# A cross-interaction tower: bf16 halves of the row numbers, six more fields of tile 1 read by matmul instead of by gather, the context product moved forward, and every tile turned behind the first chunk of a group

**Trace summary.** The page is one execution under the profiler, slowest core; times in us unless marked ns, Lnnn a source line. Parts: engine busy times, 40 slices in busy tenths (PEclk is TensorE's granted clock), DMA queues, the critical chain, the costliest instruction groups (busy, mean ns, idle before and its releaser), DMA issues.

```text
span 258.0 us, 5034 instructions
## 1 busy us (share of the span) xinstructions
PE 237.0 (92%) x2072; PEld 215.8 (84%) x2072; DVE 141.3 (55%) x267; ACT 81.9 (32%) x144; POOL 131.5 (51%) x140
## 2 busy tenths in 40 slices
PE   3907999899987999999999999999999999999996
PEld 3807966587977989998989899999898999999795
DVE  6789851557962387662644784453478744343100
ACT  2472083312344322314524231163243221122303
POOL 6787877777777777777777777760000000000000
PEclk9975986999995999999999999999999999999999
DMA  6489000477740477773017777600277672000000
GB/s 181 107 288 356 9 5 8 155 219 226 238 132 9 128 225 212 220 202 99 10 33 217 215 219 215 186 10 1 78 228 246 216 222 59 0 3 0 3 0 0
DMA packets 22697, 33.39 MB, mean 129 GB/s; under 512 B 5096, under 2 KB 9211, under 8 KB 22548
## 3 DMA queue, kind: packets, MB, share of 16 engines
q1 hardware_dynamic: 18452, 32.00, 38.3%
q0 software_dynamic: 4224, 1.09, 4.3%
HBM read 6.95 MB, written 0.00 MB: 27 GB/s over the span
## 4 chain that ended last, share of the span: by engine, by line
PE 67%; POOL 20%; issue 6%; DMA 3%; ACT 3%; ACTq 0%
PE bank L814 33%; POOL emb L400 20%; PE bank L850 15%; PE bank L838 8%; PE bank L799 2%; PE bank L867 2%; DMA emb<-in_tbl,ids 2%; PE bank L822 2%; PE bank L859 1%; ACT ext L421 1%; PE bank L860 1%; DMA ids<-in_ids 1%; PE bank L1005 1%; PE bank L874 1%; ACT z_sb L256 0%
## 5 line engine op out<-in xcount | busy, mean ns | idle before, releaser
L400 POOL DMA_INDIRECT emb<-in_tbl,ids x132 | 130.2, 987 | 41.3 <-issue 39.9
L814 PE MATMUL bank<-wr,right 117*128 117x128 f32 x768 | 96.6, 279 | 0.4 <-DVE right L599 0.2
L814 PEld LDWEIGHTS bank<-wr,right 117*128 117x128 f32 x768 | 90.6, 194 | 3.6 <-issue 2.1
L599 DVE TENSOR_TENSOR right<-right,bank 117x1024 f32<-117x1024 f32 x47 | 57.0, 1213 | 11.6 <-DMA right<-turned 11.6
L850 PE MATMUL bank<-z_sb,w 128*128 128x128 f32 x312 | 40.3, 281 | 0.5 <-ACT z_sb L256 0.5
L256 DVE COPY z_sb<-bank 128x320 f32<-128x320 f32 x32 | 22.5, 707 | 32.5 <-PE bank L838 32.5
L850 PEld LDWEIGHTS bank<-z_sb,w 128*128 128x128 f32 x312 | 36.5, 191 | 3.0 <-issue 2.1
L256 ACT COPY z_sb<-bank 128x320 f32<-128x320 f32 x32 | 22.7, 714 | 49.6 <-PE bank L838 49.6
L838 PE MATMUL bank<-diag,x_sb 64*128 64x160 f32 x256 | 25.8, 320 | 1.7 <-ACT turned L407 0.8
L838 PEld LDWEIGHTS bank<-diag,x_sb 64*128 64x128 f32 x256 | 18.5, 186 | 5.9 <-issue 3.2
L609 DVE TENSOR_TENSOR diag<-bank,own 128x156 f32<-128x156 f32 x64 | 16.0, 312 | 12.9 <-PE bank L822 12.9
(11 more groups left out here) (112 smaller groups left out, 175.3 us busy)
## 6 DMA issues: line engine op xcount, KB each, us to landing
right<-turned SPq DMA_DIRECT2D x94, 234.0 KB
left<-turned SPq DMA_DIRECT2D x45, 78.0 KB
w<-in_w SPq DMA_DIRECT2D x1, 2496.0 KB
emb<-in_tbl,ids POOLq DMA_INDIRECT x132, 2.5
wt<-in_wt SPq DMA_DIRECT2D x2, 512.0 KB, 10.3
z_sb<-in_tbl SPq DMA_DIRECT2D x9, 62.5 KB
right<-in_tbl SPq DMA_DIRECT2D x6, 78.1 KB
right<-in_w SPq DMA_DIRECT2D x1, 448.0 KB, 3.2
```

The source lines that it names most:

```text
L400: nc.gpsimd.indirect_dma_start(out=emb[:, t % NE, f * D:(f + 1) * D], out_offset=None, in_=A[f"tbl_{f}"], in_offset=bass.IndirectOffsetOnA ...
L599: nc.vector.tensor_tensor(right[rc % NR][0:R], right[rc % NR][0:R], ps_left[q % 2][0:R, :].unsqueeze(1).to_broadcast([R, 2, COLS]), ALU.mu ...
L814: last = nc.tensor.matmul(x[:, j * O:(j + 1) * O], prod[:, j * P:(j + 1) * P], wr[0:r, k, :], start=(k == 0 and j == 0), stop=(k == KT - 1 ...
```

**Timings so far.**

| what | before |
|---|---|
| median of three runs | 258.89 us |
| profiled execution, its own time and its span | 260.13 us, 258.0 us |
| PE (TensorE matmul) busy | 237.0 us, 92% of the span |
| DVE (VectorE) busy | 141.3 us, 55% |
| ACT (ScalarE) busy | 81.9 us, 32% |
| POOL (GpSimd) busy | 131.5 us, 51% |
| POOL gathers (L400) | 132, of 987 ns in the mean, and 39.9 us of issue between them |
| one-hot compare for 6 fields (L669), 9 fields (L665), DVE | 410 ns, 512 to 517 ns each |
| DMA emb<-in_tbl,ids behind the last gather of tile 1, in the chain | 5.06 us, from 69.87 |

**Reference program.**

```python
B, M0, D = 512, 39, 16                      # rows, fields, embedding width
e = stack([tbl_f[ids[:, f]] for f in range(39)], axis=1)      # 39 tables: 9 of 1000 rows, 6 of 1250,
                                                              # the others of 12500 and 125000
def cin(X0, weights):                        # two layers of 128 outputs
    Xi, res = X0, []
    for W in weights:
        z = einsum('bmd,bnd->bdmn', X0, Xi).reshape(B, D, -1)
        Xi = einsum('bdp,po->bod', z, W); res.append(Xi)
    return sum(concatenate(res, axis=1), axis=-1)
h = concatenate([cin(e, [W0, W1]), dense_ctx], axis=1)        # 256 + 16 columns
h = relu(h @ W_top1 + b_top1)                                 # 512
h = relu(h @ W_top2 + b_top2)                                 # 256
y = h @ W_top3
```

**Modification.** It makes four edits. The six tables of 1250 rows are looked up in tile 1 as well, so tile 1 has 24 gathers instead of 30; ten more compares and the sums stand ahead of tile 0's turned copies on VectorE. The row numbers are broadcast as two bf16 parts with a bf16 identity instead of one fp32 matmul. The context part comes ahead of the look-ups, from other PSUM banks, and its three input DMAs ahead of the six mid-sized tables. `turn_chunk` is 0 for every tile (it was 1 for tiles 2 and 3), and `UNREAD` is 3 instead of 5.

```diff
-UNREAD = 5
+UNREAD = 3
 def turn_chunk(q):
-    return 0 if q < GROUPS else 1
+    return 0
-        looked = [look + mid, look]
+        looked = [look + mid, look + mid]
-        ps_ctx = [bank[7], bank[6], bank[1], bank[7]]
+        ps_ctx = bank[0:4]
 # SyncE: wt1_ctx, ctx_t, b1 are now loaded ahead of the mid tables
 # ScalarE
+            nc.scalar.copy(ident16[:, :], ident[:, :]).then_inc(s_ident16, 1)
...
             nc.scalar.copy(look_parts[:, :, :, 0, :], look_tbl[:, :, :, :]).then_inc(s_look_part, 1)
+            act.wait_ge(s_ctx_in, 16 * 3)
+            take_ctx(0)
             act.wait_ge(s_look_rest, 1)
             nc.scalar.copy(look_parts[:, :, :, 1, :], look_tbl[:, :, :, :]).then_inc(s_look_part, 1)
+            take_ctx(1)
             act.wait_ge(s_mid_tbl, 16 * NM)
             nc.scalar.copy(mid_parts[:, :, :, 0, :], mid_tbl[:, :, :, :]).then_inc(s_mid_part, 1)
+            take_ctx(2)
+            take_ctx(3)
...
-            act.wait_ge(s_ctx_in, 16 * 3)
-            take_ctx(0)
-            take_ctx(1)
             for i in range(3):
                 extend_early(0, i)
...
-            take_ctx(2)
-            take_ctx(3)
...
-                    if turns_first(q + 1) and q >= GROUPS and 1 <= i < 3:
+                    if turns_first(q + 1) and 1 <= i < 3:
                         extend_early((q + 1) // GROUPS + 1, i - 1)
-                    if turns_first(q + 1) and q < GROUPS and i == 2:
-                        extend_early(1, 0)
-                        extend_early(1, 1)
 # VectorE
+            nc.vector.tensor_copy(ids_parts[0][:, :, :], ids_f[:, :, :]).then_inc(s_ids_part, 1)
+            dve.wait_ge(s_ids_part, 1)
+            nc.vector.tensor_tensor(ids_parts[1][:, :, :], ids_f[:, :, :], ids_parts[0][:, :, :],
+                                    ALU.subtract).then_inc(s_ids_part, 1)
...
             for n in range(LOOK_S // 2, LOOK_S):
                 compare(1, n)
+            dve.wait_ge(s_mid, 1)
+            for n in range(MID_S):
+                compare_mid(1, n)
+            dve.wait_ge(s_mid, 2)
+            add_parts(1, ps_mid, mid)
             take_turned_d(0)
 # TensorE
-                    nc.tensor.matmul(ps_look_ids[n // 4][0:LOOK_P, n % 4 * TILE:(n % 4 + 1) * TILE],
-                                     ids_f[:, t, f:f + 1].to_broadcast([P, LOOK_P]), ident[:, :],
-                                     start=True, stop=True).then_inc(s_look_ids, 1)
+                    for part in range(2):
+                        last = nc.tensor.matmul(ps_look_ids[n // 4][0:LOOK_P, n % 4 * TILE:(n % 4 + 1) * TILE],
+                                                ids_parts[part][:, t, f:f + 1].to_broadcast([P, LOOK_P]), ident16[:, :],
+                                                start=(part == 0), stop=(part == 1))
+                    last.then_inc(s_look_ids, 1)
...
             broadcast_ids(1)
+            pe.wait_ge(s_where, 1)
+            pe.wait_ge(s_ctx_in, 16 * 3)
+            for m in range(M1):
+                part_of_ctx(m)
             look_up(0)
+            pe.wait_ge(s_from_ctx, M1)
             place_weights(0)
             place_weights(1)
-            look_up_mid()
+            look_up_mid(0)
             for k2 in range(2, KT):
                 place_weights(k2)
-            part_of_ctx(0)
-            pe.wait_ge(s_look_emb, len(looked[0]))
-            part_of_ctx(1)
+            look_up(1)
             pe.wait_ge(s_wr_a, len(ps_place))
             pe.wait_ge(s_wr_d, len(ps_place))
-            part_of_ctx(2)
-            look_up(1)
-            pe.wait_ge(s_from_ctx, 2)
-            part_of_ctx(3)
-            pe.wait_ge(s_ext, 1)
             for n in range(UNREAD):
                 nc.tensor.matmul(ps_unread[:, :], ...)
+            look_up_mid(1)
             turn_tile(0)
```

More of the change, by code:

```diff
@@ L140, in cin_tower @@
         NL1, NM = len(look), len(mid)
-        looked = [look + mid, look]
+        looked = [look + mid, look + mid]
         def in_banks(t):
-            ends = [0, NL1, NL1 + NM][:len(looked) - t + 1]
+            ends = [0, NL1, NL1 + NM]
             cuts = sorted(set(range(0, ends[-1], 4)) | set(ends))
@@ L186, in cin_tower @@
         ids_f = sb("ids_f", [P, LOOK_T, NF])
+        ids_parts = [sb(f"ids_part{p}", [P, LOOK_T, NF], BF16) for p in range(2)]
+        ident16 = sb("ident16", [P, P], BF16)
         z_room = [z_all[0:LOOK_P, p, :, :].rearrange("p m b -> p (m b)") for p in range(2)]
@@ L213, in cin_tower @@
         mid_end = mid_end + NM * MID_S * D * PARTS // 2
-        mid_ids = spare[0:LOOK_P, mid_end:mid_end + NM * TILE // 2].bitcast(F16).rearrange("p (n b) -> p n b", b=TILE)
-        mid_end = mid_end + NM * TILE // 2
+        mid_ids = [spare[0:LOOK_P, n:n + NM * TILE // 2].bitcast(F16).rearrange("p (n b) -> p n b", b=TILE)
+                   for n in (mid_end, mid_end + NM * TILE // 2)]
+        mid_end = mid_end + NM * TILE
         mid_hot = spare[0:LOOK_P, mid_end:mid_end + NM * MID_S * TILE // 2].bitcast(
@@ L270, in cin_tower @@
         s_number = sem("s_number")
+        s_ids_part = sem("s_ids_part")
+        s_ident16 = sem("s_ident16")
         s_fields = sem("s_fields")
@@ L342, in _ @@
                 sp.dma_start(look_tbl[:, n, :, :], A[f"tbl_{f}"].rearrange("(p s) d -> p s d", s=LOOK_S)).then_inc(s_look_tbl, 16)
-            for n, f in enumerate(mid):
-                sp.dma_start(mid_tbl[:, n, :, :], A[f"tbl_{f}"].rearrange("(p s) d -> p s d", s=MID_S)).then_inc(s_mid_tbl, 16)
             sp.dma_start(wt1_ctx[:, :], A["wt1_ctx"]).then_inc(s_ctx_in, 16)
@@ L347, in _ @@
             sp.dma_start(b1[:, :], A["b1"]).then_inc(s_ctx_in, 16)
+            for n, f in enumerate(mid):
+                sp.dma_start(mid_tbl[:, n, :, :], A[f"tbl_{f}"].rearrange("(p s) d -> p s d", s=MID_S)).then_inc(s_mid_tbl, 16)
             sp.dma_start(w1[:, :, :], A["w1"]).then_inc(s_w1, 16)
@@ L441, in take_left @@
                 act.wait_ge(s_left_in[q % NL], 48 * ((q + 1) // NL))
-                if q == 1:
-                    act.wait_ge(s_from_ctx, M1)
                 if q >= 2:
@@ L482, in _ @@
             nc.scalar.copy(warm[:, :], ids[0:1, 0, 0:1])
+            act.wait_ge(s_ident, 16)
+            nc.scalar.copy(ident16[:, :], ident[:, :]).then_inc(s_ident16, 1)
             for t in range(LOOK_T):
@@ L485, in _ @@
                     act.wait_ge(s_look_ids, sum(len(looked[u]) for u in range(t)) + min(4 * b + 4, len(looked[t])))
-                    to = look_ids[t][:, n0:n1, :] if n0 < NL1 else mid_ids[:, n0 - NL1:n1 - NL1, :]
+                    to = look_ids[t][:, n0:n1, :] if n0 < NL1 else mid_ids[t][:, n0 - NL1:n1 - NL1, :]
                     nc.scalar.copy(to, ps_look_ids[b][0:LOOK_P, col:col + (n1 - n0) * TILE].rearrange(
@@ L666, in compare, with compare_mid @@
                                         ALU.subtract, ALU.is_equal).then_inc(s_look_hot, 1)
-            def compare_mid(n):
-                nc.vector.tensor_scalar(mid_hot[:, n, :, :], mid_ids[:, :, :], float(n), look_first_f[:, 1:2],
+            def compare_mid(t, n):
+                nc.vector.tensor_scalar(mid_hot[:, n, :, :], mid_ids[t][:, :, :], float(n), look_first_f[:, 1:2],
                                         ALU.subtract, ALU.is_equal).then_inc(s_mid_hot, 1)
@@ L688, in _ @@
             nc.vector.tensor_copy(ids_f[:, :, :], ids[:, 0:LOOK_T, :]).then_inc(s_ids_f, 1)
+            dve.wait_ge(s_ids_f, 2)
+            nc.vector.tensor_copy(ids_parts[0][:, :, :], ids_f[:, :, :]).then_inc(s_ids_part, 1)
+            dve.wait_ge(s_ids_part, 1)
+            nc.vector.tensor_tensor(ids_parts[1][:, :, :], ids_f[:, :, :], ids_parts[0][:, :, :],
+                                    ALU.subtract).then_inc(s_ids_part, 1)
             dve.wait_ge(s_ident, 16)
@@ L713, in _ @@
             for n in range(MID_S // 2):
-                compare_mid(n)
+                compare_mid(0, n)
             dve.wait_ge(s_look_part, 2)
@@ L805, in layer1 @@
                 r = R if i else ROWS0
-                if i == 0 and q == 1:
-                    pe.wait_ge(s_from_ctx, M1)
                 if i == 0 and q >= 2:
@@ L894, in look_up, with look_up_mid @@
                 last.then_inc(s_look, 1)
-            def look_up_mid():
+            def look_up_mid(t):
                 pe.wait_ge(s_mid_part, 2)
                 pe.wait_ge(s_mid_rest, 2)
-                pe.wait_ge(s_mid_hot, MID_S)
+                if t:
+                    pe.wait_ge(s_look_emb, len(looked[0]))
                 for i in range(MID_S):
+                    pe.wait_ge(s_mid_hot, t * MID_S + i + 1)
                     for n in range(NM):
@@ L926, in _ @@
             last.then_inc(s_fields, 1)
-            pe.wait_ge(s_ident, 16)
-            pe.wait_ge(s_ids_f, 2)
+            pe.wait_ge(s_ident16, 1)
+            pe.wait_ge(s_ids_part, 2)
             broadcast_ids(0)
@@ L931, in _ @@
             broadcast_ids(1)
+            pe.wait_ge(s_where, 1)
+            pe.wait_ge(s_ctx_in, 16 * 3)
```

(17 more changed lines are left out.)

**Predicted.** From 85 us on TensorE was taken as the limit, with gains only in the two turnings ahead. 258.9 - 5.6 (tile 1) - 0.5 (tile 0) - 0.8 (tiles 2 and 3) = 252.0 us, range 249.8 to 255.0.

**After the run.** Change in run time: -1.4%.

The changed kernel takes 256.14 us (median of four runs, 254.14 to 258.46) against 258.69 us for the kernel before beside it; the ratio is 0.986 (0.9823 to 0.9896). It is faster, by 2.6 us in the medians and 3.6 us by the ratio, where 6.9 were predicted, and it lies above the range.

A forecast was written before the change was run, and what follows sets the result against it.

The forecast's parts named there:

- Tile 0's turning would start 1.6 us earlier, at 41.2, and win 0.5 us in all: Turning of tile 0: look-ups trail VectorE's compares, ending about 40.4, so it starts near 41.2; 0.5 us won.
- The idea that the bf16 broadcasts bring nothing alone: Ahead of tile 0's turning: the broadcasts act where tile 0's gathers set the end, and win nothing alone.
- A lower clock would cost 1.1 us at tile 0 (1.6 less the 0.5 counted): Turning of tile 0: clock may be low longer, with fewer unread matmuls before gapped look-ups; only 0.5 us counted won.
- Tile 1 would win 5.6 us: Turning of tile 1: the gather wait goes, 2.9 us, and without the clock's fall work shrinks about 2.7 us.
- the sum: Whole kernel: 258.9 less 5.6 at tile 1, 0.5 at tile 0, 0.8 at tiles 2 and 3, is 252.0 us.
- Tiles 2 and 3 would win 0.4 us each: Turnings of tiles 2 and 3: a chunk now stands between turning and interaction; some 0.4 us each, 0.8 us.
- The way that the prediction named as the strongest to be slower: Tile 0's turned copies delayed, clock at half, tile 1's wait kept: about 2 us lost, 261 us; chance of slower 0.04.

**Why the prediction was wrong.**

**The main cause.** Ahead of the first chunk the changed kernel loses time where it was to win some, because VectorE holds up GpSimd's gathers of tile 0. With the bf16 broadcasts VectorE gets the row numbers earlier and works without a pause from 9 to 26 us; a gather begun at 13.24 us then takes 4.47 us instead of about 1 (3.52 us in a second profile of the same kernel). The last gather that ScalarE's first copy of tile 0 needs starts at 36.86 us (33.32 before), ScalarE begins at 39.40 (35.80 before), and the first chunk begins 2.2 us later than before (0.9 us in the second profile). Seven short pauses of VectorE, with nothing left out, bring that gather to 1.25 us, the first chunk from 51.17 (49.84) to 45.34 us and the time from a ratio of 0.986 and 0.992 (two measurements) to 0.978, 252.7 us. The fp32 broadcast alone, put back into the changed kernel, restores VectorE's gaps, brings the gather to 1.84 us and the first chunk to 47.16, and gives 254.8 us, ratio 0.984: by the traces the broadcast that was thought neutral cost 2.7 to 4.0 us there; the ratios alone do not tell the two kernels apart (0.9762 to 0.9913 against 0.9823 to 0.9896). From the first chunk to the end of the span these kernels and the two profiles of the changed one agree within 2 us (204.8, 204.4, 203.6 and 205.5 us); they differ in what stands ahead of it. The rest of the miss lies behind the turning of tile 1, where TensorE has 1.1 us of new waits in one profile and 2.3 in the other.

The two long gathers of the first profile each end 0.12 us behind the end of a run of VectorE compares (17.71 against 17.59 us, 31.11 against 30.99); that of the kernel before does, too (33.01 against 32.89). The Trainium skill, page "SBUF — State Buffer", section "Who interferes with whom", says that VectorE and GpSimd share a pair of ports, which a VectorE instruction in a two-port mode takes as an exclusive lock, and one with two SBUF inputs against a GpSimd read. The same page of the Trainium skill, section "A bandwidth-pool intuition that's wrong (but worth ruling out)", says that GpSimd cannot write a DMA's descriptors meanwhile and resumes about 115 ns behind the end of the VectorE instruction. The 0.12 us agree with that; that the compares run in a two-port mode no row shows. Not all rows agree: in the second profile the second long gather ends 0.82 us behind its compares, and with the seven pauses a gather begun at 14.71 us takes its usual 0.94 us beside a subtraction with two SBUF inputs (14.75 us, 1.36 us long).

**Tile 0's turning would start 1.6 us earlier, at 41.2, and win 0.5 us in all: wrong, this step failed.** It took the arrival of the fields, with `ext` ready at 39.96 us, as given, and counted only what TensorE and VectorE do behind it. `ext` was ready near 43.4 (42.2 in the second profile), and the turning started at 43.52 (42.29) against 42.80: 2.2 and 0.9 us were lost up to the first chunk. The trace of the kernel before already had the sign, a gather of 2.52 us under four compares just ahead of the last one that ScalarE's first copy needs:

```profile
30.49 2.52 POOL L400 DMA_INDIRECT emb<-in_tbl,ids  x1 [0.30 <-issue]
...
31.10 1.79 DVE L665 TENSOR_SCALAR z_sb<-turned,look_first_f 125x1152 bf16<-125x1152 f16 x4
...
33.32 0.95 POOL L400 DMA_INDIRECT emb<-in_tbl,ids  x1 [0.30 <-issue]
```

The idea that the bf16 broadcasts bring nothing alone left out what they set off: they close two gaps of VectorE (0.89 and 0.80 us in the trace of the kernel before).

**A lower clock would cost 1.1 us at tile 0 (1.6 less the 0.5 counted): right in kind.** TensorE stands for 5 us ahead of the turning, the granted clock is 0.50 from about 41 to 46 us, and the 16 transposes take 3.75 us instead of 2.43. With the seven pauses TensorE waits 0.44 us, the clock is back at 0.95 to 1.00 from 38 us on, and they take 2.05. So the 5.8 us that the pauses win at the first chunk are 4.0 us of earlier start and 1.7 us of shorter transposes. The second profile has 4.67 us of idle time and 3.74 us of transposes. Here the low clock comes with the idle time and goes with it, so it belongs to the same cause.

**Tile 1 would win 5.6 us: right in kind, too large.** The wait of 2.93 us is gone, and the clock stays at 1.00 through the turning. From the end of the first chunk of group 3 (76.16 us before, 78.88 after) to the turning of `e` in group 4 (100.18 and 98.14) it is 24.0 us before and 19.3 after, 4.8 us won; in the second profile it is 20.5 us, 3.5 won. What is missing are new waits between 87 and 96 us that the sum put at nothing: the right-hand rows of group 4 arrive late (a DMA wait of VectorE of 1.0 us) and TensorE waits 0.4 for the product, then 0.2 and 0.5 us at the interaction. In the second profile these three are 0.4, 0.6 and 1.3 us. With the six fields gathered again the kernel took 263.75 us against 257.85; a wait of 4.65 us and the clock of 0.50 come back, and the stretch behind the first chunk is 4.2 us longer: the fields do take such a wait away.

**Tiles 2 and 3 would win 0.4 us each: right.** From one turning of `e` to the next across the tile's turning it is 13.41 and 13.42 us before (125.85 to 139.26, 175.70 to 189.12) and 12.97 and 12.97 after (123.57 to 136.54, 172.98 to 185.95), 0.45 us each. This is read from the traces; no run put the place of the turning back alone.

**The sum.** Behind the first chunk 5.4 us were won where 6.4 were predicted (4.8 + 0.9, less 0.5 lost in the first three groups, and 0.2 elsewhere); ahead of it 2.2 us were lost where 0.5 were to be won. That makes 1.0 us of the miss behind the first chunk and 2.7 ahead of it. In the second profile it is the other way about: 3.6 us were won behind it and 0.9 lost ahead of it, a miss of 2.8 and 1.4. So both terms failed, and which weighs more is not settled. That the kernel with the seven pauses lands at 252.7 us, beside the forecast of 252.0, is luck: ahead of its first chunk it wins 3.6 us where 0.5 were counted, and behind it 4.3 where 6.4 were. The way that the prediction named as the strongest to be slower, turned copies delayed by VectorE's added compares, did not happen: the compares and sums end at 39.26 us, 4.3 us before TensorE turns, and the clock is full again by 48 us, before the first chunk.

Not settled is which moment of a gather VectorE must meet to block it: in the changed kernel the gather begun at 11.52 us under eight compares takes only 1.41 us, and the next one, begun at 13.2 us, takes 4.47 in one profile and 3.52 in another. How much of the spread of the changed kernel's runs (254 to 258.5 us) that explains was not measured either.

**What to carry to other kernels.**

When gathers issued by GpSimd set a start, read their lengths beside VectorE's timeline: one well above its usual length points at a VectorE run over it. Making the producer of VectorE's input faster can lengthen them, because it closes the pauses in which GpSimd gets in; a few waits of VectorE on its own results open them again, but one behind every instruction cost VectorE 6.5 us here, as much as the gathers gave. And a wait of TensorE is to be priced with the low clock behind it: here, behind 2.9 us of waiting for tile 1, the 16 transposes alone took 3.75 us instead of 1.98.

**What the runs showed of the hardware that was not expected.**

- A wait of VectorE for its own last result costs about the same behind a short instruction as behind a long one: 0.16 us for each compare of 768 columns (five take 2.39 us instead of 1.73) and 0.13 us behind a subtraction of 1.36 us (the next instruction starts 1.39 us behind its start instead of 1.26). So it is dear between short instructions.
- Two distances between the end of a VectorE instruction and the end of a held gather recur: 0.12 us (three of the long ones above), and 0.82 us, as the second long one of the second profile, one of 1.66 us begun at 18.02 in the first (it ends at 19.68, a subtraction at 18.86), and, within 0.01 us, the one of 2.08 us with a pause everywhere (18.34 against 17.53). What decides between the two was not tried.
- With a wait behind every VectorE instruction ahead of the chunks the first 21 gathers end at 31.18 us; before the change they end at 34.27. So the kernel before loses at least 3.1 us of gathering to VectorE, too, of which 1.6 at four compares of tile 1 (2.52 instead of 0.95 us).
- The granted clock falls without much idle time as well: in the kernel before it is 0.50 from 38 to 43 us, with PE busy for all of it, and 0.75 at 36 to 38 us, where PE is busy for 2.00 of 2.00 us, mostly with look-up matmuls of 48 columns; the last 2 us ahead of that have 0.2 us of idle time.
